# A four-stage convolution kernel: two of its four normalisations made by GpSimd

## The chip, the cores and the metric

The kernel runs on one core of a Trainium2 chip. The metric is the time of one execution on the device, in microseconds. The core has TensorE (matrix products, PE in the profile), VectorE (DVE), ScalarE (ACT), GpSimd (POOL) and SyncE (SP, which only issues transfers here). Each works through its own list of instructions in order. They meet at semaphores.

## The reference

The input is x, 8 images of 16 channels and 128 x 128 points, float32. Four stages run one behind the other, and each adds to x:

```python
x = x + _L0_conv_ref(_gn(x), L0_conv_w_experts, L0_conv_bias, L0_conv_fc_w, L0_conv_fc_b)
x = x + _L1_conv_ref(_gn(x), L1_conv_weight)
x = x + _L2_conv_ref(_gn(x), 8)
x = x + _L3_conv_ref(_gn(x), L3_conv_w1, L3_conv_w2, L3_conv_w3, L3_conv_w4, L3_conv_w5)
```

`_gn` normalises each image in 8 groups of channels: `(g - m) / sqrt(s + 1e-5)`, with mean and variance of the group. Stage 0 is a 3 x 3 convolution with reflected edges, whose kernel is a mixture of three experts; a softmax over the pooled, normalised image gives the weights. Stage 1 takes the absolute value and convolves each channel with one 3 x 3 kernel. Stage 2 is a mean over a box of 17 x 17 points. Stage 3 sums the eight neighbours of each point, then runs five 1 x 1 layers with 64 hidden channels, ELU behind the first four.

## The kernel before

**Layout.** Eight rows times 16 channels lie on the 128 partitions; an image is 16 such row blocks of 128 points, 2048 columns, in four chunks of 512. All images stay in `xs`, and each stage adds into them.

**Numbering.** The code counts the four normalisations from 0. Normalisation 0 writes `y0` for stage 0 (ScalarE, `normal0`, L578 and on: four ACTIVATE with scale and bias, L583, and after every second chunk two copies of edge columns, L588 and L589). Normalisation 1 writes `y1` (ScalarE, `normal1`, L597, two halves). Normalisation 2 writes `y2` (GpSimd, `normal2`, two passes a chunk: a product with the scale, L494, and a sum with the shift, L496). Normalisation 3 writes `y3`, a view of `box_sum` (VectorE, `normal3`, L1035, two TENSOR_SCALAR of 1024 columns). The title of the change counts 0 and 3 as first and third; this text calls normalisation 0 the first and normalisation 3 the third, as it does, and normalisations 1 and 2 "the second" and "the box normalisation".

**Statistics.** VectorE takes them chunk by chunk (L927), merges them (L933, L935), TensorE sums over groups (L677), VectorE makes the variance (L942, L944, L947), and GpSimd makes scale and shift (`scales`, L467 and L470).

**Transfers.** The windows of stages 0 and 1 are shifted copies of `y0` and `y1`, made by transfers in SP's queue (L339 to L359). The stacks of stage 3 hold the neighbour sums and `y3`, laid out for the layers (L373 to L376). The neighbour sums come from GpSimd (`near_sums`, L513 and L517, two additions a chunk).

**Rounds.** After a start-up, round t from 1 to 8 is written out by hand on each engine as 16 slots, 4 for each quarter p of image t-1, one for each ELU layer l. Rounds 2 to 4 are a hardware loop. In slot 4p + l TensorE runs the layer of image t-1 (L751 for the first, L757 for the others, and behind each first layer L764, the last layer of the quarter before). ScalarE makes a RELU (L609) and an EXP (L617) for each of four blocks m, and VectorE joins them (L995). Behind the layer every engine does its part of the earlier stages: stage 2 of image t (VectorE's scans of `y2`, L1028, in slots 1, 2, 3 and 5; TensorE's box matmuls, L701, in slots 2 to 8; evacuations L983), stage 1 of image t+1 (window matmuls L732, slots 9 to 12; evacuations L981), stage 0 of image t+2 (slot 13 into the next round; L978). `normal0(t + 2, ...)` stands on ScalarE in slots 6 to 9, `normal1` in slots 4 and 5, and `normal3(t, ...)` on VectorE in slots 10 and 11. In round 1 some are a slot later. `has(t + 2)` is true in rounds 1 to 5, `has(t)` in rounds 1 to 7.

**GpSimd's order in a round.** `scales(t+1, 1)`, `mix` and `spread` of image t+2 (the mixed kernel), `edges3(t)` (zero columns beside `y3`, L503), `scales(t, 3)`, `near_sums(t)`, `scales(t+3, 0)`, `scales(t+1, 2)`, `normal2(t+1)`.

**SP's order in a round.** Store of image t-2, windows of `y1` of image t+1, windows of `y0` of image t+2, stacks of image t in two halves.

Of the kernel before, what the change touches and what calls it, by code (L numbers as in the profile page):

```python
# [11 lines left out]
ALU = mybir.AluOpType  # L12
# [4 lines left out]
B, C, H, W = 8, 16, 128, 128  # L17
R = 8
K = H // R
P = R * C  # L20
N = K * W
Q = 4
KB = K // Q
# [52 lines left out]
def build(nc, x, w_experts, conv_bias, fc_w, fc_b, w_depth, w1, w2, w3, w4, w5, con_early, con_channel, con_late, out):  # L76
    with ExitStack() as ctx:
# [6 lines left out]
        def sem(name):  # L84
            return ctx.enter_context(nc.semaphore(name))
# [92 lines left out]
        y3_written = sem("y3_written")  # L178
        y3_edges = sem("y3_edges")
        y2_scaled = sem("y2_scaled")  # L180
        box_rows = sem("box_rows")
        near_pairs_done = sem("near_pairs_done")
        near_pairs_first = sem("near_pairs_first")
# [25 lines left out]
        def sample(i, j=None):  # L209

            if j is None:
                return xs[:, bass.ds(i * N, N)]
            return xs[:, bass.ds(i * N + j * CH, CH)]

        def blocks(t, j):
            return t[:, j * KB:(j + 1) * KB, :]
# [68 lines left out]
        def has(i):  # L285

            return not isinstance(i, int) or 0 <= i < B
# [159 lines left out]
        def _(pool):  # L447
# [39 lines left out]
            def normal2(i, c):  # L487
# [7 lines left out]
                pool.wait_ge(y2_scaled, Q * i + c + 1 - Q)  # L495
                pool.tensor_tensor(rows, rows, two, ALU.add).then_inc(y2_written, 1)  # L496

            def edges3(i):

                pool.wait_ge(conv_mm[2], Q * i + Q)  # L500
                pool.nop(nofuse=True)
                for at in (0, W + 1):
                    pool.memset(y3[:, :, at:at + 1], 0.0).then_inc(y3_edges, 1)  # L503

            def near_sums(i, c):

                if c == 0:
                    for h in range(2):
                        pool.wait_ge(stack_in[h], STACK * i)
                pool.wait_ge(y3_edges, 2 * i + 2)  # L510
                pool.wait_ge(y3_written, 2 * i + c // 2 + 1)
                y, o = blocks(y3, c), blocks(near_sum, c)
                pool.tensor_tensor(o, y[:, :, 0:W], y[:, :, 1:W + 1], ALU.add).then_inc(near_pairs_done, 1)  # L513
                pool.wait_ge(near_pairs_done, Q * i + c - 1)
                if isinstance(i, int) and i == 0 and c == 2:
                    pool.wait_ge(near_rows, 2)
                pool.tensor_tensor(o, o, y[:, :, 2:W + 2], ALU.add).then_inc(near_rows, 1)  # L517

            def one(t):
                if has(t + 1):  # L520
                    scales(t + 1, 1)
                if has(t + 2):
                    mix(t + 2)
                    spread(pool, t + 2)
                if has(t):
                    edges3(t)
                    scales(t, 3)
                    for c in range(Q):
                        near_sums(t, c)
                if has(t + 3):  # L530
                    scales(t + 3, 0)
                if has(t + 1):
                    scales(t + 1, 2)
                    for c in range(Q):
                        normal2(t + 1, c)
# [25 lines left out]
        def _(act):  # L561
# [71 lines left out]
            def one(t):  # L633
                first = isinstance(t, int) and t == 1
                for p in range(4):
                    for l in range(LAYERS):
                        at = 4 * p + l
                        elu(t - 1, p, l)
                        if has(t + 1):
                            if at - first in (4, 5):  # L640
                                normal1(t + 1, at - first - 4)
                        if has(t + 2):
                            if at == 5 + first:
                                softmax_exp(t + 2)
                            if at in (6, 7, 8, 9):
                                normal0(t + 2, at - 6)

            for c in range(Q):
                normal0(0, c)
# [224 lines left out]
        def _(dve):  # L874
# [156 lines left out]
            def normal3(i, h):  # L1031
                if h == 0:
                    dve.wait_ge(norm_step[3], i * NORM + NORM)
                rows = slice(h * K // 2, (h + 1) * K // 2)
                dve.tensor_scalar(y3[:, rows, 1:W + 1], sample(i).rearrange("p (k w) -> p k w", w=W)[:, rows, :], st[3][:, 0:1],  # L1035
                                  st[3][:, 1:2], ALU.mult, ALU.add).then_inc(y3_written, 1)

            def normal2_first():

# [6 lines left out]
            def near_first():  # L1046

                normal3(0, 0)
                normal3(0, 1)
                dve.wait_ge(y3_edges, 2)  # L1050
                dve.wait_ge(y3_written, 2)
                for c in range(2):
                    y, o = blocks(y3, c), blocks(near_sum, c)
                    dve.tensor_tensor(o, y[:, :, 0:W], y[:, :, 1:W + 1], ALU.add).then_inc(near_pairs_first, 1)
                    dve.wait_ge(near_pairs_first, c + 1)
                    dve.tensor_tensor(o, o, y[:, :, 2:W + 2], ALU.add).then_inc(near_rows, 1)  # L1056

            def one(t):
                first = isinstance(t, int) and t == 1
                for p in range(4):  # L1060
                    for l in range(LAYERS):
# [36 lines left out]
                        if has(t):  # L1098
# [19 lines left out]
                                merge_stats(t, 3)  # L1118
                            if at == 9:
                                group_var(t, 3)  # L1120
                            if at in (10, 11):
                                normal3(t, at - 10)
                        if has(t + 2):
                            if at == 3 + first:
                                pool_features(t + 2)
# [123 lines left out]
```

## Time and profile before

| | |
|---|---|
| median of three runs | 779.21 us (777.38 to 780.77) |
| the profiled execution | 782.74 us, with a span of 780.0 us |
| TensorE busy | 642.8 us, 82% of the span |
| VectorE busy | 614.4 us, 79% |
| ScalarE busy | 565.8 us, 73% |
| GpSimd busy | 199.7 us, 26% |
| chain that ended last, by engine | TensorE 44%, VectorE 22%, ScalarE 20% |
| ScalarE, L583, 32 chunks of 512 columns | 26.0 us, 831 ns each |
| VectorE, L1035, 1024 columns | 904 ns and 1282 ns each in its two groups |

The profile shows one execution. Busy times of TensorE contain matmuls that wait inside a group, so 82% is not its peak rate. The first 137 us are start-up; then come seven rounds of about 80 us and a shorter last one. A timeline row gives the start from the span's begin, the length, and the idle time of the engine before it with what ended it; rows of like instructions are merged.

### The profile page before, as it was taken

How to read it: one execution, taken by the hardware profiler on the slowest of the kernel's cores; microseconds unless marked ns; L12 is line 12 of the kernel's file. 1: busy time of each engine (PE TensorE's matmuls, PEld its weight loads, DVE VectorE, ACT ScalarE, POOL GpSimd, SP SyncE). 2: the span in 40 equal slices, each digit the busy share in tenths (PEclk: the TensorE clock that was granted, in tenths of full speed). 3: DMA queues.
4: the chain of work that ended last, by engine and by line, in shares of the span. 5: the costliest groups of instructions: out<-in, count | busy, mean ns of one | idle time of the engine just before them, and what ended most of it. 6: DMA issues, size and time to landing. Idle time of an engine off the chain costs nothing.

```text
span 780.0 us, 12570 instructions
## 1 busy us (share of the span) xinstructions
PE 642.8 (82%) x3886; PEld 204.7 (26%) x3886; DVE 614.4 (79%) x1102; ACT 565.8 (73%) x1081; POOL 199.7 (26%) x291
## 2 busy tenths in 40 slices
PE   0242844999989999899989998999899889899992
PEld 0121221333223332333223322332233223222220
DVE  1352775598989898889898998878887898779993
ACT  0112110689888987899889988998798878898882
POOL 1302014402540244023511352025300440140000
PEclk9975876899999999999999999999999999999996
DMA  5759488108875645263624472455340440062002
GB/s 98 137 93 178 105 179 189 38 13 155 180 142 121 149 104 118 54 146 81 152 54 108 109 161 55 110 110 134 83 93 18 111 105 1 0 149 67 1 0 54
DMA packets 69791, 77.10 MB, mean 99 GB/s; under 512 B 7650, under 2 KB 57330, under 8 KB 69746
## 3 DMA queue, kind: packets, MB, share of 16 engines
q1 hardware_dynamic: 65216, 70.72, 41.5%
q10 hardware_dynamic: 4530, 5.82, 4.1%
q8 instruction: 24, 0.39, 0.2%
q14 instruction: 21, 0.17, 0.1%
HBM read 9.14 MB, written 8.39 MB: 22 GB/s over the span
## 4 chain that ended last, share of the span: by engine, by line
PE 44%; DVE 22%; ACT 20%; issue 6%; DMA 5%; SPq 2%; POOL 0%; DVEq 0%; POOLq 0%
PE pz L757 13%; PE pz L751 10%; PE pc L732 9%; ACT u L609 8%; PE pc L701 8%; ACT u L617 7%; DVE g L995 7%; DMA win<-y 3%; DVE u L991 3%; DVE bn L927 3%; ACT u L614 3%; PE po L764 3%; DVE box_sum L1028 2%; DMA xs<-in_x_dram 2%; DVE g_last L995 1%
## 5 line engine op out<-in xcount | busy, mean ns | idle before, releaser
L609 ACT ACTIVATE u<-pz 128x512 f32<-128x512 f32 x472 | 275.0, 599 | 97.9 <-PE pz L751 59.4
L995 DVE SCALAR_TENSOR_TENSOR g<-u,pz 128x512 f32<-128x512 f32 x384 | 252.1, 683 | 62.5 <-ACT u L617 58.9
L757 PE MATMUL pz<-g,wT 64*64 64x512 f32 x1536 | 278.2, 610 | 15.3 <-DVE g L995 12.3
L617 ACT ACTIVATE u<-u 128x512 f32<-128x512 f32 x472 | 287.8, 638 | 1.3
L757 PEld LDWEIGHTS pz<-g,wT 64*64 64x64 f32 x1536 | 73.8, 132 | 195.9 <-issue 194.8
L751 PE MATMUL pz<-stack,wT 96*128 96x512 f32 x256 | 121.8, 615 | 2.6 <-DVE g_last L995 2.2
L732 PE MATMUL pc<-win,t 64*32 64x512 f32 x1392 | 95.4, 650 | 25.4 <-DMA win<-y 13.7
L701 PE MATMUL pc<-box_sum,box_mat 128*128 128x512 f32 x180 | 92.3, 630 | 11.0 <-DVE box_sum L1028 11.0
L927 DVE BATCH_NORM_STATS2 bn<-xs 128x6 f32<-128x512 f32 (+1 forms) x128 | 82.9, 683 | 20.2 <-DMA xs<-in_x_dram 18.3
L467 POOL TENSOR_TENSOR stat<-stat,con 128x1 f32<-128x1 f32 x32 | 22.5, 703 | 272.8 <-DVE stat L947 272.8
L995 DVE SCALAR_TENSOR_TENSOR g_last<-u,pz 128x512 f32<-128x512 f32 x128 | 82.7, 682 | 10.9 <-ACT u L617 9.3
L751 PEld LDWEIGHTS pz<-stack,wT 96*128 96x128 f32 x256 | 46.6, 193 | 72.3 <-issue 72.2
L677 PE MATMUL psm<-stat,con 128*128 128x2 f32 x64 | 13.0, 273 | 56.7 <-DVE stat L935 56.7
L597 ACT ACTIVATE y<-xs,stat 128x1024 f32<-128x1024 f32 (+1 forms) x16 | 19.8, 1247 | 45.6 <-POOL stat L470 45.6
L701 PEld LDWEIGHTS pc<-box_sum,box_mat 128*128 128x128 f32 x180 | 30.6, 192 | 72.2 <-issue 47.0
L732 PEld LDWEIGHTS pc<-win,t 64*32 64x32 f32 x1392 | 24.0, 112 | 88.9 <-issue 88.9
L1028 DVE TENSOR_TENSOR_SCAN box_sum<-y 128x580 f32<-128x580 f32 x32 | 43.2, 1356 | 0.0
L513 POOL TENSOR_TENSOR near_sum<-box_sum 128x512 f32<-128x512 f32 x30 | 31.7, 1058 | 40.4 <-DVE box_sum L1035 40.4
L583 ACT ACTIVATE y<-xs,stat 128x512 f32<-128x512 f32 (+1 forms) x32 | 26.0, 831 | 19.7 <-DMA win<-y 10.0
L517 POOL TENSOR_TENSOR near_sum<-near_sum,box_sum 128x512 f32<-128x512 f32 x30 | 37.1, 1235 | 4.3 <-DVE near_sum L1056 2.0
L764 PE MATMUL po<-g_last,w5T 128*32 128x512 f32 x256 | 34.6, 614 | 2.8 <-DVE g_last L995 2.8
L614 ACT ACTIVATE u<-u 128x512 f32<-128x512 f32 x40 | 25.2, 630 | 10.1 <-DVE u L991 10.1
(87 smaller groups left out, 366.8 us busy)
## 6 DMA issues: line engine op xcount, KB each, us to landing
win<-y SPq DMA_DIRECT2D x56, 260.0 KB, 4.2
win<-y SPq DMA_DIRECT2D x56, 195.0 KB, 4.3
out_dram<-xs SPq DMA_DIRECT2D x8, 1024.0 KB
stack<-box_sum SPq DMA_DIRECT2D x60, 128.0 KB, 3.8
stack<-near_sum SPq DMA_DIRECT2D x30, 256.0 KB, 4.0
xs<-in_x_dram SPq DMA_DIRECT2D x7, 1024.0 KB
stack<-near_sum SPq DMA_DIRECT2D x30, 192.0 KB, 3.4
win<-y ACTq DMA_DIRECT2D x8, 260.0 KB, 7.9
```

The lines of the kernel that those rows point to most:

```text
L517: pool.tensor_tensor(o, o, y[:, :, 2:W + 2], ALU.add).then_inc(near_rows, 1)
L609: act.activation(u[:, m, :], pz[:, m, :], ACT.Relu, scale=-1.0, bias=0.0).then_inc(relu_done, 1)
L614: act.activation(u[:, m, :], u[:, m, :], ACT.Exp).then_inc(exp_done, 1)
L617: act.activation(u[:, m, :], u[:, m, :], ACT.Exp, scale=-1.0).then_inc(exp_done, 1)
L701: mm = pe.matmul(chunk_bank(i, c), box_mat[:, d, :], box_sum[:, c * KB + d:(c + 1) * KB + d, RAD:RAD + W], start=d == 0, stop=d == 2)
L732: last = pe.matmul(pair_banks(i, k, n)[2 * C * m:2 * C * m + 2 * C, h, :], mat[rows, kw, :], blocks(win[m // 2], n + 2 * h)[rows, :, kw:kw ...
L751: pe.matmul(pz[:, m, :], wT[0:6 * C, 0, :], blocks(stack[m], q)[0:6 * C], start=True, stop=True).then_inc(z_mm, 1)
L757: last = pe.matmul(pz[to, m, :], wT[rows, l, rows], g[rows, m, :], start=True, stop=True)
L764: last = pe.matmul(po[32 * m:32 * m + 32, :], w5T[:, m % 2, :], elus(LAYERS - 1)[:, m, :], start=True, stop=True)
L927: dve.bn_stats(bn[k][:, c, :], sample(i, c)).then_inc(stat_step[k], 1)
L995: dve.scalar_tensor_tensor(out=elus(l)[:, m, :], in0=u[:, m, :], scalar=-1.0, in1=pz[:, m, :], op0=ALU.add, op1=ALU.max).then_inc(g_writte ...
L1028: dve.tensor_tensor_scan(own_rows(box_sum, c).rearrange("p k w -> p (k w)"), y2[:, c * n + BOX:(c + 1) * n + BOX], y2[:, c * n:(c + 1) * n ...
```

## The change

GpSimd makes normalisation 0 of images 3 to 7 and normalisation 3 of images 1 to 7, in the form that `normal2` has: for each chunk of 512 columns one TENSOR_TENSOR with the broadcast scale and one with the broadcast shift. ScalarE's `normal0` stays for images 0 to 2 in the start-up and leaves the rounds; VectorE's `normal3` stays for image 0. The new `normal0(t+2)` stands at the head of GpSimd's round, with its edge copies. The new `normal3(t)` alternates with the neighbour sums: two chunks normalised, two summed, and again. The counts of the semaphores follow.

```diff
+            def normal0(i, c):
+                if c == 0:
+                    pool.wait_ge(norm_step[0], i * NORM + NORM)
+                    pool.wait_ge(win0_in, WIN0 * i)
+                rows = blocks(y0, c)[:, :, 1:W + 1]
+                one, two = (st[0][:, n:n + 1].unsqueeze(2).to_broadcast([P, KB, W]) for n in range(2))
+                pool.tensor_tensor(rows, sample(i, c).rearrange("p (k w) -> p k w", w=W), one, ALU.mult).then_inc(y0_scaled, 1)
+                pool.wait_ge(y0_scaled, Q * i + c + 1 - 3 * Q)
+                pool.tensor_tensor(rows, rows, two, ALU.add).then_inc(y0_written, 1)
+                if c % 2:
+                    half = slice((c - 1) * KB, (c + 1) * KB)
+                    pool.wait_ge(y0_written, Y0 * i + 2 * c)
+                    pool.nop(nofuse=True)
+                    pool.tensor_copy(y0[:, half, 0:1], y0[:, half, 2:3]).then_inc(y0_written, 1)
+                    pool.tensor_copy(y0[:, half, W + 1:W + 2], y0[:, half, W - 1:W]).then_inc(y0_written, 1)
+
+            def normal3(i, c):
+                if c == 0:
+                    pool.wait_ge(norm_step[3], i * NORM + NORM)
+                rows = blocks(y3, c)[:, :, 1:W + 1]
+                one, two = (st[3][:, n:n + 1].unsqueeze(2).to_broadcast([P, KB, W]) for n in range(2))
+                pool.tensor_tensor(rows, sample(i, c).rearrange("p (k w) -> p k w", w=W), one, ALU.mult).then_inc(y3_scaled, 1)
+                pool.wait_ge(y3_scaled, Q * i + c + 1 - Q)
+                pool.tensor_tensor(rows, rows, two, ALU.add).then_inc(y3_written, 1)
+
             def near_sums(i, c):
...
-                pool.wait_ge(y3_written, 2 * i + c // 2 + 1)
+                pool.wait_ge(y3_written, Q * i + c + 1)
...
             def one(t):
+                if has(t + 2):
+                    for c in range(Q):
+                        normal0(t + 2, c)
                 if has(t + 1):
                     scales(t + 1, 1)
...
                     scales(t, 3)
-                    for c in range(Q):
-                        near_sums(t, c)
+                    for h in range(2):
+                        for c in (2 * h, 2 * h + 1):
+                            normal3(t, c)
+                        for c in (2 * h, 2 * h + 1):
+                            near_sums(t, c)
...
-                            if at in (6, 7, 8, 9):
-                                normal0(t + 2, at - 6)
...
-                            if at in (10, 11):
-                                normal3(t, at - 10)
```

## Rows read from the trace of the kernel before

**Rows 1.** stretch of loop round 3: span, busy us (instructions) by engine, clock, DMA.

```profile
303.98:385.36 81.38, 75.95 (x486) 24.23 (x485) 72.52 (x129) 71.83 (x140) 26.13 (x37) 1.00 0.45 104
```

**Rows 2.** timeline of ScalarE, rounds 1 and 3: start, us, form [idle before <- releaser].

```profile
179.29 1.11 ACT L609 ACTIVATE u<-pz 128x512 f32<-128x512 f32 x2
...
194.19 1.08 ACT L609 ACTIVATE u<-pz 128x512 f32<-128x512 f32 x2
...
336.89 1.09 ACT L609 ACTIVATE u<-pz 128x512 f32<-128x512 f32 x2
...
346.69 1.08 ACT L609 ACTIVATE u<-pz 128x512 f32<-128x512 f32 x2
...
350.69 0.82 ACT L583 ACTIVATE y<-xs,stat 128x512 f32 x1
351.51 1.08 ACT L609 ACTIVATE u<-pz 128x512 f32<-128x512 f32 x2
...
356.59 1.07 ACT L609 ACTIVATE u<-pz 128x512 f32<-128x512 f32 x2
...
365.90 0.60 ACT L609 ACTIVATE u<-pz 128x512 f32<-128x512 f32 x1 [1.09 <-PE pz L751]
...
369.25 1.16 ACT L617 ACTIVATE u<-u 128x512 f32<-128x512 f32 x2
```

**Rows 3.** timeline of VectorE, round 3.

```profile
316.13 1.35 DVE L1028 TENSOR_TENSOR_SCAN box_sum<-y 128x580 f32<-128x580 f32 x1
...
340.54 1.28 DVE L995 SCALAR_TENSOR_TENSOR g<-u,pz 128x512 f32<-128x512 f32 x2 [0.32 <-ACT u L617]
...
366.93 1.76 DVE L1035 TENSOR_SCALAR box_sum<-xs,stat 128x1024 f32 x1
```

**Rows 4.** chain that ended last, round 3: start us, us, what.

```profile
344.97 3.44 PE pz L751 x8
...
350.46 2.37 PE pz L757 x16
...
353.05 1.95 PE pc L732 x32
...
364.81 1.93 PE pz L751 x4
```

**Rows 5.** timeline of TensorE, rounds 1 and 3.

```profile
181.79 3.96 PE L751 MATMUL pz<-stack,wT 96*128 96x512 f32 x8 [0.52 <-DVE g_last L995]
...
317.54 1.99 PE L701 MATMUL pc<-box_sum,box_mat 128*128 128x512 f32 x4 [0.70 <-DVE box_sum L1028]
```

**Rows 6.** timeline of GpSimd, round 3.

```profile
307.10 1.04 POOL L496 TENSOR_TENSOR y<-y,stat 128x512 f32<-128x512 f32 x1
308.10 1.04 POOL L494 TENSOR_TENSOR y<-xs,stat 128x512 f32<-128x512 f32 x1
309.21 1.04 POOL L496 TENSOR_TENSOR y<-y,stat 128x512 f32<-128x512 f32 x1
326.19 1.49 POOL L467 TENSOR_TENSOR stat<-stat,con 128x1 f32<-128x1 f32 x1 [15.93 <-DVE stat L947]
...
350.58 0.17 POOL L503 MEMSET box_sum<- 128x16 f32 x2 [1.17 <-PE pc L701]
...
363.58 1.04 POOL L513 TENSOR_TENSOR near_sum<-box_sum 128x512 f32<-128x512 f32 x1 [5.36 <-DVE box_sum L1035]
...
366.95 1.18 POOL L517 TENSOR_TENSOR near_sum<-near_sum,box_sum 128x512 f32<-128x512 f32 x1
...
381.86 0.55 POOL L467 TENSOR_TENSOR stat<-stat,con 128x1 f32<-128x1 f32 x1 [7.11 <-DVE stat L947]
```

**Rows 7.** timeline of the DMA queue of SP, round 3.

```profile
376.76 0.52 SPq L373 DMA_DIRECT2D stack<-near_sum  x1
```

**Rows 8.** timeline of VectorE in the start-up, image 0.

```profile
115.30 1.41 DVE L1056 TENSOR_TENSOR near_sum<-near_sum,box_sum 128x512 f32<-128x512 f32 x1
...
117.35 0.69 DVE L1056 TENSOR_TENSOR near_sum<-near_sum,box_sum 128x512 f32<-128x512 f32 x1
```

More of the change, by code:

```diff
@@ L180, in build @@
         y2_scaled = sem("y2_scaled")
+        y3_scaled = sem("y3_scaled")
+        y0_scaled = sem("y0_scaled")
         box_rows = sem("box_rows")
@@ L1035, in normal3 @@
                 dve.tensor_scalar(y3[:, rows, 1:W + 1], sample(i).rearrange("p (k w) -> p k w", w=W)[:, rows, :], st[3][:, 0:1],
-                                  st[3][:, 1:2], ALU.mult, ALU.add).then_inc(y3_written, 1)
+                                  st[3][:, 1:2], ALU.mult, ALU.add).then_inc(y3_written, 2)
             def normal2_first():
@@ L1050, in near_first @@
                 dve.wait_ge(y3_edges, 2)
-                dve.wait_ge(y3_written, 2)
+                dve.wait_ge(y3_written, 4)
                 for c in range(2):
```

## Prediction

> **What bounds the kernel now.** I read the stretch of one round of the loop first (303.98 to 385.36), then the timelines of ScalarE, VectorE and the chain through it, slot by slot, then GpSimd. "Relu n" is the start of ScalarE's first RELU of slot n. A round takes 81.38 us, with TensorE at 75.95 (much of it matmuls that wait inside a group), VectorE 72.52, ScalarE 71.83 and GpSimd 26.13 us busy, TensorE's clock at its upper level, 2.4 GHz (1.00) [rows 1]. No engine is full, so the question is which of them sets each slot.
>
> Slots 6 to 9, where the four first normalisations stand, look bound by ScalarE: it has no idle time between relu 6 at 336.89 and relu 10 at 356.59. A slot without an extra is 4.00 us (346.69 to 350.69); the extras are 9.80 - 8.00 = 1.80 in slots 6 and 7 together (336.89 to 346.69), 0.82 in slot 8 (350.69 to 351.51) and 5.08 - 4.00 = 1.08 in slot 9, with the edge copies [rows 2]. But TensorE has a second path through the same slots. The last join of slot 6 ends at 340.54 + 1.28 = 341.82 [rows 3], 4.93 after relu 6. TensorE then finishes layer 7, does box matmuls, and at 344.97, 3.15 later, starts the first-layer block L751, behind which it has no gap until the first L757 at 350.46 [rows 4]. Relu 9 comes at 351.51, 6.54 after the block began. So relu 9 cannot come before relu 6 + 4.93 + 3.15 + 6.54 = relu 6 + 14.62, whatever ScalarE does between: 336.89 + 14.62 = 351.51, exactly where it is. Two equal paths run side by side, and the change shortens one. Relu 6 follows the second normalisation, which stays.
>
> **First normalisation off ScalarE, rounds 1 to 5.** In a loop round ScalarE gives up 1.80 + 0.82 + 1.08 = 3.7 us. The extras of slots 6, 7 and 8 buy nothing up to relu 9, by the sum above. What is left comes behind it. From the start of an L751 block to its RELU are 1.09 us (364.81 [rows 4] to 365.90 [rows 2]), so with the block at 344.97 relu 8 comes at 346.06, not 346.69: 0.63 earlier. It then runs at the pace of the block, which stretches a slot: in slot 12 the last EXP ends 4.51 after the relu (369.25 + 1.16 - 365.90), against 4.12 where ScalarE is full. So the joins of slot 8, the evacuation behind them and the window matmuls at 353.05 [rows 4], which then set relu 10 (ScalarE alone would allow 351.51 + 4.00 = 355.51), come 0.3 to 0.63 earlier. I take 0.5 for each of rounds 2 to 5, between the two. From there TensorE, the joins and the evacuations follow one another to the round's end, so it stays.
>
> In round 1 the other normalisation and the softmax stand one slot later, in front of the first chunk, and the L751 block at 181.79 waits 0.52 for a join that ScalarE made late [rows 5]. With the first 0.70 gone (as long as in the loop, 0.82 less the overlap), relu 7 moves from 179.29 to 178.6, the block to 181.2, relu 9 to 187.8 (6.6 later), relu 10 to 192.25 (4.4 more, as ScalarE's 4.00 and a wait for the windows), against 194.19 [rows 2]: 1.9 us. Sum: 1.9 + 4 x 0.5 = **3.9 us gained**. Ends: 2 (pacing takes half) and 6.
>
> **Third normalisation off VectorE, rounds 1 to 7: nothing.** It costs VectorE 1.76 in slot 11, where it collides [rows 3], and delays the first joins of slot 12. But the last one waits for ScalarE's last EXP, which ends at 370.41 [rows 2]; that row doesn't move with it. If that cover were gone, it would be worth up to 1.7 a round. On GpSimd the order becomes two chunks normalised, two summed, twice. A chunk costs 1.00 + 1.11 = 2.11 us (307.10, 308.10, 309.21), a sum 2.27 (363.58 to 368.13, two of them). VectorE's statistics are ready at the same time as before, and the scales that follow end near 358.2 (the wait for them is in slot 9), so the first half is ready at 358.5 + 4.2 + 4.5 = 367.2, and was ready at 368.13 (366.95 + 1.18); the second at 376.0 [rows 6]. SP issued the second half's transfers from 376.76 on, when the first half's were out [rows 7], so SP, not GpSimd, sets it before and after. Behind the sums on GpSimd stand the scales of the next images, the nearest asked at 381.86 [rows 6], when GpSimd is free. Cost 0, ends 0 and +0.5 per round. VectorE's tiny operations with two SBUF inputs in slots 9 and 12 now meet GpSimd passes; slack of about 0.4 hides part. Counted at nothing, end 0.6 a round.
>
> **First normalisation on GpSimd: 8 passes and 4 small copies at the head of each round.** They follow the box normalisation, whose last pass ends at 309.21 + 1.04 = 310.25 [rows 6], and need 4 x 2.11 = 8.4 us. The copies are in no row. The nearest are a memset pair of 128x16 at 0.17 (350.58) and a pass over 512 columns, 1.04 [rows 6]; I take 0.2 for each of 128x8, by the first. GpSimd is then busy until about 320. SP starts these windows behind the other windows, as before, so the earlier y0 wins and costs nothing. Behind the passes wait the scales of slot 4, asked at 326.19 [rows 6]: free by then.
>
> But VectorE's first scan runs at 316.13 [rows 3], in the middle of these passes. It has two SBUF inputs, and TensorE waits for it (0.70 us idle at 317.54 [rows 5]); the chain goes through it and its delay reaches the round's end. The trace shows what a collision costs. A two-input L1056 took 1.41 us where its twin took 0.69 [rows 8]; L1035 took 1.76 beside a GpSimd sum [rows 3]; GpSimd's L467, caught by a scan, took 1.49 [rows 6]. Each ends as the other engine's instruction ends, plus its own time. So a scan loses between 0 and 1.04, one pass. The phase repeats in every loop round: chunks 0 and 1 with copies from 310.3 to 315.1, the next pass to 316.1, so the scan meets the seam between two passes and may lose little or a whole one. I take 0.6 in each of the five rounds: **3.0 us lost**, ends 0 and 5.2. The second scan comes when GpSimd is about through: 0, end 1.04 a round.
>
> The Trainium skill (SBUF — State Buffer, Who interferes with whom) says that a VectorE instruction with two SBUF inputs and a GpSimd one that reads SBUF exclude each other for a whole instruction, whoever comes first. It doesn't say whether a waiting scan gets in between two passes that follow back to back: if so the sum is as above, if not it is case 3.
>
> **Sum.** 782.7 us in the profiled execution (span 780.0 and 2.7 around it) - 3.9 + 3.0 = 781.8. That execution is 3.5 above the median of the runs, 779.2; the median after is 779.2 - 0.9 = **778.3**. A measurement of this kernel can tell about 0.5%, 3.9 us, from no change.
>
> **The cases.** (1) As forecast, 0.60. With the ends of its terms: 775 to 781.
>
> (2) ScalarE's time comes back, 0.15. The TensorE path is shorter than I read, since matmul groups contain waiting. For it: ScalarE has no idle time in slots 6 to 9. Against: the path ends to the hundredth where relu 9 is. All of it would be 5 x 3.7 = 18.5, less 3.0: 763.7; half of it 773.
>
> (3) The scan is kept out for longer, 0.17: slower. A pass can start before the one ahead has ended (308.10 against 307.10 + 1.04 [rows 6]); if the scan can't get in there it waits two, 2.1 us, and the second scan one. Up to 3.1 x 5 = 15.6 - 3.9: 790.9. It decides from 1.6 us a round on, where 8.0 - 3.9 = 4.1 is lost: 783.3. For it: no scan in this trace has met a queue of passes. Against: L1056 and L1035 were let in after one instruction.
>
> (4) GpSimd is late with the third normalisation, 0.08. The next round's first block waits for the stacks. Against: GpSimd goes from 26 to 44 busy of 81 us, and the first half is no later. If a stack came 1 us late in each of seven rounds: 785. The Trainium skill (GPSIMD Engine Reference, Engine selection) advises VectorE for such work, GpSimd being about two times slower with two inputs; by that rule this case would be the likely one, while the rows give 1.5 times (1.04 against 0.69) and a free engine.
>
> **Numbers.** The range takes case 1 whole, the near half of case 2 and case 3 to its deciding point: 773.5 to 783.5. Faster by over 0.5% (below 775.3): most of case 2 and the low edge of case 1, 0.20. Slower by over 0.5%: most of cases 3 and 4, 0.17. Within: 0.63.
>
> **What would show it.** Right: ScalarE idle, released by TensorE, for over 2 us a round in slots 6 to 9; relu 9 still 14.6 after relu 6; the first scan of rounds 1 to 5 at 1.4 to 2.4 us, the others as now; rounds of 81.0 to 82. Wrong: relu 6 to relu 9 well under 14.6 (case 2); the first scan over 2.5 or the second over 2 (case 3); TensorE waiting for a stack transfer (case 4).

## The result, and the profile after

The changed kernel takes **782.9 us** in the median (781.58 to 784.78, five runs) against 779.21 of the kernel before (777.38 to 780.77), a ratio of 1.0056 with a 95% interval of 1.0033 to 1.0079. It is slower, by 2.6 to 6.2 us, where I had forecast 0.9 us faster. A repetition gave 1.0068 (1.0032 to 1.0103). Two slow executions of the kernel before (785.6 and 1947 us) are left out of the ratios of this text.

The page of the profile after (span 779.0, execution 781.58 us): busy time by engine, the chain by line, and three groups (count, busy us, mean ns of one, idle time ahead and its main releaser):

```profile
PE 637.5 (82%) x3886; PEld 202.6 (26%) x3886; DVE 607.5 (78%) x1088; ACT 551.5 (71%) x1041; POOL 304.4 (39%) x407
...
PE pz L790 14%; PE pz L784 10%; PE pc L765 9%; PE pc L734 9%; ACT u L644 6%; DVE g L1028 6%; ACT u L652 5%; DMA win<-y 4%; DVE u L1024 3%; DVE box_sum L1061 3%; PE po L797 3%; ACT u L649 3%; DVE bn L960 2%; DMA xs<-in_x_dram 2%; SPq L341 2%
...
L765 PE MATMUL pc<-win,t 64*32 64x512 f32 x1392 | 96.2, 656 | 27.0 <-DMA win<-y 16.0
...
L1061 DVE TENSOR_TENSOR_SCAN box_sum<-y 128x580 f32<-128x580 f32 x32 | 47.1, 1479 | 0.0
```

The work has moved: ScalarE is busy 14.3 us less, VectorE 6.9 less, GpSimd 104.7 more. In the changed kernel L784 is the old L751, L790 the old L757, L765 the old L732 (window matmuls), L734 the old L701 (box matmuls), L1061 the old L1028 (scan), L644 the old L609 (RELU), L1028 the old L995 (join), L1014 the old L981; L507 and L509 are the two passes of the new first normalisation.

First the round of the loop, as [rows 1]; then ScalarE in slots 6 to 10, as [rows 2]:

```profile
303.69:385.31 81.62, 75.33 (x491) 24.20 (x485) 71.71 (x127) 69.02 (x132) 44.14 (x58) 1.00 0.47 103
```

```profile
337.51 1.09 ACT L644 ACTIVATE u<-pz 128x512 f32<-128x512 f32 x2
...
346.49 0.60 ACT L644 ACTIVATE u<-pz 128x512 f32<-128x512 f32 x1 [0.74 <-PE pz L784]
347.35 0.60 ACT L644 ACTIVATE u<-pz 128x512 f32<-128x512 f32 x1 [0.26 <-PE pz L784]
...
352.14 1.09 ACT L644 ACTIVATE u<-pz 128x512 f32<-128x512 f32 x2 [1.14 <-PE pz L790]
...
356.55 1.09 ACT L644 ACTIVATE u<-pz 128x512 f32<-128x512 f32 x2 [0.28 <-PE pz L790]
```

Relu 6 to relu 9 are 352.14 - 337.51 = 14.63 us, and ScalarE, once without a gap here, waits 2.42 us for TensorE. Relu 10 comes 19.04 after relu 6, against 19.70 before. The path through TensorE that the prediction read is there, to the hundredth.

Now the first scan of the same round, on VectorE, then two passes of GpSimd and TensorE's box matmuls; it answers to [rows 3] and [rows 5]:

```profile
315.92 2.19 DVE L1061 TENSOR_TENSOR_SCAN box_sum<-y 128x580 f32<-128x580 f32 x1
...
315.84 1.04 POOL L509 TENSOR_TENSOR y<-y,stat 128x512 f32<-128x512 f32 x1
316.84 2.10 POOL L507 TENSOR_TENSOR y<-xs,stat 128x512 f32<-128x512 f32 x1
...
318.16 1.99 PE L734 MATMUL pc<-box_sum,box_mat 128*128 128x512 f32 x4 [1.55 <-DVE box_sum L1061]
```

The pass at 315.84 began 0.08 us before the scan was due. The scan lost 0.84 (2.19 against 1.35), GpSimd's next pass, which was queued right behind, lost 1.06 (2.10 against 1.04), and TensorE waits 1.55 where it waited 0.70. Gain and loss nearly cancel in a loop round: 81.60 against 81.37. Most of the loss is elsewhere, in **round 1**, where two waits of TensorE are each followed by matmuls that run slow. TensorE's timeline, then stretches of 2 us there (columns as in [rows 1]; the third figure from the end is the granted clock):

```profile
150.00 3.16 PE L734 MATMUL pc<-box_sum,box_mat 128*128 128x512 f32 x4 [2.21 <-DVE box_sum L1061]
...
208.73 3.56 PE L765 MATMUL pc<-win,t 64*32 64x512 f32 x32 [3.45 <-DMA win<-y]
```

```profile
150.00:152.00 2.00, 2.00 (x3) 0.82 (x4) 2.00 (x4) 0.37 (x1) 1.92 (x3) 0.65 0.00 0
152.00:154.00 2.00, 2.00 (x7) 0.31 (x9) 2.00 (x4) 0.00 (x0) 1.13 (x3) 0.50 0.00 0
154.00:156.00 2.00, 2.00 (x18) 0.66 (x11) 0.68 (x1) 1.34 (x3) 0.00 (x0) 0.99 0.00 0
208.00:210.00 2.00, 1.27 (x16) 0.51 (x24) 2.00 (x5) 0.50 (x1) 1.83 (x3) 0.66 1.11 183
210.00:212.00 2.00, 2.00 (x24) 0.25 (x8) 1.07 (x3) 0.00 (x0) 0.00 (x1) 0.50 1.04 161
212.00:214.00 2.00, 2.00 (x24) 0.51 (x16) 0.00 (x0) 0.66 (x2) 0.00 (x0) 0.99 1.15 210
```

The wait of 3.45 us is for the shifted windows of the first normalised tensor of image 3, in slot 13. In the trace of before the box matmuls wait 1.52 us, and the window matmuls 0.72, for VectorE:

```profile
154.66 1.97 PE L701 MATMUL pc<-box_sum,box_mat 128*128 128x512 f32 x4 [1.52 <-DVE box_sum L1028]
...
210.75 1.95 PE L732 MATMUL pc<-win,t 64*32 64x512 f32 x32 [0.72 <-DVE xs L981]
```

Behind both waits the clock is at its lower level, 1.2 GHz (0.50), and L734 takes 3.16 us in place of 1.97, L765 3.56 in place of 1.95. Before, the clock is 1.00 in these stretches.

### The profile page after: what moved, and what is told of

It reads as the page before. It is cut to its first block, busy times and chain, and to the rows that moved or that the text cites. A ratio compares the mean times of both kernels' runs of the same rounds, so it can differ in the third digit from the quotient of the medians.

```text
span 779.0 us, 12664 instructions
## 1 busy us (share of the span) xinstructions
PE 637.5 (82%) x3886; PEld 202.6 (26%) x3886; DVE 607.5 (78%) x1088; ACT 551.5 (71%) x1041; POOL 304.4 (39%) x407
## 4 chain that ended last, share of the span: by engine, by line
PE 47%; DVE 20%; ACT 14%; DMA 6%; issue 6%; SPq 3%; ACTq 1%; POOL 0%; DVEq 0%; POOLq 0%
PE pz L790 14%; PE pz L784 10%; PE pc L765 9%; PE pc L734 9%; ACT u L644 6%; DVE g L1028 6%; ACT u L652 5%; DMA win<-y 4%; DVE u L1024 3%; DVE box_sum L1061 3%; PE po L797 3%; ACT u L649 3%; DVE bn L960 2%; DMA xs<-in_x_dram 2%; SPq L341 2%
## 5 line engine op out<-in xcount | busy, mean ns | idle before, releaser
L644 ACT ACTIVATE u<-pz 128x512 f32<-128x512 f32 x472 | 275.6, 598 | 113.6 <-PE pz L784 57.4
L1028 DVE SCALAR_TENSOR_TENSOR g<-u,pz 128x512 f32<-128x512 f32 x384 | 251.4, 682 | 69.2 <-ACT u L652 66.0
L790 PE MATMUL pz<-g,wT 64*64 64x512 f32 x1536 | 274.4, 608 | 15.9 <-DVE g L1028 13.0
L790 PEld LDWEIGHTS pz<-g,wT 64*64 64x64 f32 x1536 | 73.2, 132 | 194.7 <-issue 193.8
L784 PE MATMUL pz<-stack,wT 96*128 96x512 f32 x256 | 121.1, 612 | 2.1 <-DVE g_last L1028 1.7
L765 PE MATMUL pc<-win,t 64*32 64x512 f32 x1392 | 96.2, 656 | 27.0 <-DMA win<-y 16.0
L734 PE MATMUL pc<-box_sum,box_mat 128*128 128x512 f32 x180 | 92.1, 628 | 14.1 <-DVE box_sum L1061 14.1
L1028 DVE SCALAR_TENSOR_TENSOR g_last<-u,pz 128x512 f32<-128x512 f32 x128 | 83.4, 681 | 15.0 <-ACT u L652 13.8
L784 PEld LDWEIGHTS pz<-stack,wT 96*128 96x128 f32 x256 | 45.9, 191 | 71.5 <-issue 71.4
L734 PEld LDWEIGHTS pc<-box_sum,box_mat 128*128 128x128 f32 x180 | 30.1, 189 | 74.7 <-issue 48.0
L765 PEld LDWEIGHTS pc<-win,t 64*32 64x32 f32 x1392 | 24.3, 113 | 90.5 <-issue 90.4
L1061 DVE TENSOR_TENSOR_SCAN box_sum<-y 128x580 f32<-128x580 f32 x32 | 47.1, 1479 | 0.0
L480 POOL TENSOR_SCALAR wmix<-wc,route 128x144 f32<-128x144 f32 x8 | 5.2, 653 | 92.6 <-DVE route L1000 92.6
L546 POOL TENSOR_TENSOR near_sum<-near_sum,box_sum 128x512 f32<-128x512 f32 x30 | 35.5, 1183 | 4.3 <-DVE near_sum L1089 2.0
```

The source lines that it names most:

```text
L644: act.activation(u[:, m, :], pz[:, m, :], ACT.Relu, scale=-1.0, bias=0.0).then_inc(relu_done, 1)
L734: mm = pe.matmul(chunk_bank(i, c), box_mat[:, d, :], box_sum[:, c * KB + d:(c + 1) * KB + d, RAD:RAD + W], start=d == 0, stop=d == 2)
L765: last = pe.matmul(pair_banks(i, k, n)[2 * C * m:2 * C * m + 2 * C, h, :], mat[rows, kw, :], blocks(win[m // 2], n + 2 * h)[rows, :, kw:kw ...
L784: pe.matmul(pz[:, m, :], wT[0:6 * C, 0, :], blocks(stack[m], q)[0:6 * C], start=True, stop=True).then_inc(z_mm, 1)
L790: last = pe.matmul(pz[to, m, :], wT[rows, l, rows], g[rows, m, :], start=True, stop=True)
L1028: dve.scalar_tensor_tensor(out=elus(l)[:, m, :], in0=u[:, m, :], scalar=-1.0, in1=pz[:, m, :], op0=ALU.add, op1=ALU.max).then_inc(g_writte ...
```

## The experiments

Theory A: the change costs a scan that waits for a GpSimd pass, and a wait for round 1's windows, and gains ScalarE's share. Rivals: the third normalisation on GpSimd is what costs; the clock or the scan alone makes the loss; ScalarE gives more back than I read. All runs stand in one table. A round is counted from the first L751 (L784) of slot 0 to the next, in the kernel's own profiled execution. Round 1 is given without the 1.0 us by which its first matmul block is longer in some executions, of either kernel (6.37 against 5.37 us; 1.4 us in after_n0_mid). Every row of rounds is one execution. "Windows" is TensorE's wait for them, in us, in slot 13 of round 1, or "none" where it waits 0.72 for VectorE.

| kernel | round 1 | round 3 | round 5 | first scan, round 3 | windows | ratio, 95% interval |
|---|---|---|---|---|---|---|
| before | 84.7 | 81.37 | 81.03 | 1.35 | none | 1 |
| before_again | 84.7 | 81.39 | 81.03 | 1.35 | none | 0.9994 (0.9960, 1.0027) |
| after | 89.7 | 81.62 | 81.11 | 2.19 | 3.45 | 1.0056 (1.0033, 1.0079) |
| after_again | 88.8 | 81.56 | 81.08 | 2.16 | 2.56 | 1.0068 (1.0032, 1.0103) |
| n0_only | 88.4 | 81.60 | 81.43 | 2.19 | 2.13 | 1.0027 (1.0003, 1.0051) |
| n3_only | 84.9 | 81.36 | 81.01 | 1.35 | 0.95 | 0.9999 (0.9979, 1.0020) |
| after_n0_mid | 83.7 | 80.74 | 80.27 | 1.35 | 1.16 | 0.9986 (0.9957, 1.0015) |
| after_pad | 84.9 | 80.82 | 80.28 | 1.41 | 1.90 | 1.0008 (0.9979, 1.0038) |
| before_y0_left_out | 85.3 | 80.74 | 80.29 | 1.35 | 2.51 | 0.9969 (0.9941, 0.9997) |
| after_load_late | 85.5 | 81.60 | 81.10 | 2.18 | none | 1.0104 (1.0072, 1.0135) |
| after_load_early | 85.5 | 81.62 | 81.13 | 2.18 | none | 1.0020 (0.9998, 1.0042) |
| before_load_early | 84.7 | 81.37 | 81.02 | 1.35 | none | 1.0001 (0.9980, 1.0023) |
| mid_loads_early | 94.5 | 80.79 | 80.29 | 1.35 | 8.55 in slot 9 | 1.0108 (1.0083, 1.0133) |
| mid_load5_early | 83.3 | 80.79 | 80.28 | 1.35 | none | **0.9928 (0.9902, 0.9955)** |

### Each part alone

**n0_only** keeps the third normalisation on VectorE:

```diff
-                    for h in range(2):
-                        for c in (2 * h, 2 * h + 1):
-                            normal3(t, c)
-                        for c in (2 * h, 2 * h + 1):
-                            near_sums(t, c)
+                    for c in range(Q):
+                        near_sums(t, c)
...
+                            if at in (10, 11):
+                                normal3(t, at - 10)
```

> Normalisation 0 on GpSimd as in the changed kernel, normalisation 3 back on VectorE. Theory W (windows): in round 1 of the changed kernel TensorE waits 3.45 us for the windows of image 3 because the first half of the stacks is sent 5.5 us earlier and shares the transfers; with normalisation 3 on VectorE the stacks go later, the wait shrinks to under 1 us and the time falls to about 779 (the changed kernel 782.9, the kernel before 779.2). Theory S (scan): only the collisions of the first scan cost, they stay (2.2 us a scan in rounds 2 to 4 against 1.36), and the time stays at 782 to 783.

**n3_only** keeps the first normalisation on ScalarE:

```diff
-                if has(t + 2):
-                    for c in range(Q):
-                        normal0(t + 2, c)
...
+                            if at in (6, 7, 8, 9):
+                                normal0(t + 2, at - 6)
```

> Normalisation 3 on GpSimd alone, ScalarE keeps normalisation 0. By the prediction it is worth nothing: 779.2, within 1 us, since the last join of slot 12 waits for ScalarE's last EXP. Theory W: the stacks go earlier by about 1 us, but slot 13 is reached as late as before, so TensorE does not wait for windows in round 1: 779 to 780. Theory T (third normalisation at fault: late stacks or tiny operations held up in slots 9 and 12): 782 to 783, the whole loss.

n0_only has the long scans, the slow round 1 and the window wait, and 1.0027; n3_only has rounds 2 to 5 to 0.03 us as before, round 1 0.2 us longer, and 0.9999 (0.9979, 1.0020). Alone the third normalisation is worth nothing, and the first carries the loss. Theory W of n0_only missed: it expected a window wait under 1 us and 779, and the wait is 2.13. It is shorter than the 2.56 and 3.45 of the changed kernel, so the earlier stacks may have a part in it. Whether the third normalisation adds a little to the first one's loss (1.0027 against 1.0056 and 1.0068) can't be told, as the intervals overlap.

### The scan

**after_n0_mid** lets GpSimd do the first normalisation after the scales of slot 4, behind the scans:

```diff
-                if has(t + 2):
-                    for c in range(Q):
-                        normal0(t + 2, c)
                 if has(t + 1):
                     scales(t + 1, 1)
                 if has(t + 2):
+                    for c in range(Q):
+                        normal0(t + 2, c)
                     mix(t + 2)
```

> The changed kernel, with normalisation 0 one place later in GpSimd's round, behind the scales that are asked in slot 4; the passes then run from about 328.5 to 338 of round 3, clear of the first three scans, and may meet the fourth (slot 5, 337.5). Theory S: first scan back to 1.36 us, 0.8 us less in each of rounds 2 to 5, 3.2 in all; in round 1 TensorE's 2.2 us of idle time and its half clock behind it go too, but if theory W holds as well that gain runs into the wait for windows. So 779.5 by both, 778 by S alone, 782.9 if only W is at work.

The first scan is back at 1.35 us and a loop round falls from 81.60 to 80.74 us, so the collision costs 0.8 to 0.9 us a round, all of which reaches the round's end. Round 1 falls by much more, from 89.7 and 88.8 to 83.7: without the scan's delay the box matmuls there wait 1.52 us again and run at a clock of 1.00, and of the wait for the windows 1.16 us are left.

**after_pad** leaves everything where it is and only shifts the phase:

```diff
+        pad = sb("pad", [P, 8, 1])
...
+                    pool.nop(nofuse=True)
+                    pool.tensor_copy(pad[:, :, 0:1], y1[:, 0:8, 0:1]).then_inc(padded, 1)
+                    pool.wait_ge(padded, i - 2)
                 rows = blocks(y0, c)[:, :, 1:W + 1]
```

> The changed kernel with one copy of 128 x 8 to a tile of its own, and a wait for it, at the head of GpSimd's round, so that GpSimd's passes come 0.2 to 0.3 us later. In the changed kernel the first scan was ready 0.08 us after a pass of 1.04 us had begun, and waited 0.83 us for its end. Theory A (VectorE's scan and GpSimd's passes keep each other out, and whoever comes second waits for the end of the other's instruction): the scan now meets the seam between two passes or the last 0.2 us of one, and takes 1.4 to 1.6 us in place of 2.19; rounds 2 to 4 fall from 81.6 to 80.8 to 81.0 us, and the time by 2 to 3 us if round 1 follows. Theory B (the scan is slowed in proportion to what GpSimd does beside it, wherever it begins): it stays at 2.0 to 2.3 us and the rounds at 81.6.

VectorE and GpSimd in round 3 of after_pad:

```profile
318.85 1.41 DVE L1066 TENSOR_TENSOR_SCAN box_sum<-y 128x580 f32<-128x580 f32 x1
...
318.00 1.04 POOL L512 TENSOR_TENSOR y<-xs,stat 128x512 f32<-128x512 f32 x1
319.12 1.98 POOL L514 TENSOR_TENSOR y<-y,stat 128x512 f32<-128x512 f32 x1
```

The scan is due 0.19 us before the pass ends (318.00 + 1.04 - 318.85), is let in at the seam, and takes 1.41. GpSimd's next pass, though queued back to back, waits for it and takes 1.98. So a small shift of the phase is worth 0.8 us a round, and a scan slowed in proportion is excluded (Theory B expected 2.0 to 2.3). The time was expected to fall by 2 to 3 us; the ratios fell by 3.7 to 4.7 us (1.0008 against 1.0056 and 1.0068), but their intervals overlap, and the rounds carry the verdict. In round 1 the shift frees the first scan (1.36 us) but lets the second meet a pass (1.80), and this run still waits 1.90 us for the windows.

### ScalarE's share alone

**before_y0_left_out** is the kernel before in which ScalarE normalises one column of each block of points in place of all and makes no copies of edge columns; the first normalised tensor of images 3 to 7, and so stage 0 of them, is left out in effect.

```diff
-                                normal0(t + 2, at - 6)
+                                normal0_small(t + 2, at - 6)
...
+                act.activation(blocks(y0, c)[:, :, 1:2], sample(i, c).rearrange("p (k w) -> p k w", w=W)[:, :, 0:1], ACT.Identity,
+                               bias=st[0][:, 1:2], scale=st[0][:, 0:1]).then_inc(y0_written, 3 if c % 2 else 1)
```

> The kernel before in which ScalarE normalises only one column of 8 samples in place of each chunk's 512 columns (images 3 to 7 therefore have no right first normalised tensor): ScalarE is rid of the work as in the change, and GpSimd has none of it, so that the scan is alone. Theory A (rounds 2 to 5 gain 0.6 to 0.75 us from ScalarE's release and no more, whatever GpSimd does): rounds 2 to 4 at 80.7 to 80.8 us and round 5 at 80.3, as after_n0_mid. Theory B (more of ScalarE's 5.2 us a round comes back, and GpSimd's passes cost the rest): rounds 2 to 4 at 79.5 us or less.

```profile
301.32:382.06 80.74, 75.31 (x492) 24.07 (x485) 72.34 (x129) 69.94 (x136) 26.20 (x38) 1.00 0.46 105
...
208.76 1.95 PE L739 MATMUL pc<-win,t 64*32 64x512 f32 x32 [2.51 <-DMA win<-y]
```

ScalarE is busy 69.94 us of this round, 71.83 before and 69.02 in the changed kernel, so two thirds of its work there are gone. Even with no work in its place, the release gives 0.63 us in this round and 0.74 in round 5, as in after_n0_mid, and not 3.7. And the second row is the key to round 1: with GpSimd doing nothing new and the scan at 1.35, TensorE still waits 2.51 us for the windows, and round 1 is 0.6 us longer than before. What was gained ahead of slot 13, 1.2 us, is taken back there.

### Round 1's windows

The next kernels move the load of an image (1 MB), which in round 1 lies between the windows of `y1` and those of `y0` in SP's queue. **after_load_late** puts the load of image 5 behind the stacks, **after_load_early** puts it at the head of SP's round 1, **before_load_early** does that to the kernel before:

```diff
             def one(t):
+                if isinstance(t, int) and t == 1:
+                    sp.wait_ge(x_loaded, loaded(4))
+                    load(5)
...
                 if first:
-                    sp.wait_ge(x_loaded, loaded(4))
-                    load(5)
```

> The changed kernel, with the load of image 5 (1 MB, in SP's queue ahead of the windows of image 3 in round 1) put behind the stacks of that round. Theory W: the windows of image 3 land some 4 us earlier, the wait of 3.45 us and the 1.6 us that TensorE then loses at half clock go, 777.5 to 779. Theory S: 782.9, within 1.

> The changed kernel with the load of image 5 (1 MB) moved from the middle of round 1's transfers to its head, where in the changed kernel's trace the DMA engines have nothing to move. Theory A (of the 3.9 us that round 1 lost, some 3.5 are the wait for the windows of y0 at 208.73 and the slow clock behind it, and the load is what pushes these windows back): no wait of TensorE on a y0 window in round 1, round 1 at 86 us in place of 89.7, all later rounds as in the changed kernel (81.6), the time 4 to 5 us below the changed kernel's, 778 to 779.5. Theory B (the round lost its time to the scan and to the clock behind it at 150 us, and the windows would have been late without the load as well): round 1 stays at 88 to 90 us and the time at 781.5 to 784. After_load_late took this load out as well but put two others in the way of round 2; here no load lies in any round's windows that did not lie there before.

> The kernel before with the same move of the load, as the control. TensorE waited there 0.72 us on VectorE ahead of the middle of round 1, not on a window, so Theory A expects no change: 778.5 to 779.5, round 1 at 85.0 to 85.7 us. If the move were a gain in itself, whatever the normalisations do, this would fall by 3 us or more as well.

SP's queue in round 1 of the changed kernel, and of mid_load5_early (below), which has the load early too:

```profile
178.82 1.34 SPq L361 DMA_DIRECT2D win<-y  x2
180.20 0.72 SPq L386 DMA_DIRECT2D xs<-in_x_dram  x1
181.03 10.10 SPq L341 DMA_DIRECT2D win<-y  x5
```

```profile
178.72 1.26 SPq L361 DMA_DIRECT2D win<-y  x2
180.08 3.52 SPq L341 DMA_DIRECT2D win<-y  x5
```

Behind the load SP needs 10.10 us to issue five transfers that take it 3.52 without it. With the load early, slot 13 is as it was before, the wait for the windows gone:

```profile
211.15 1.95 PE L765 MATMUL pc<-win,t 64*32 64x512 f32 x32 [0.72 <-DVE xs L1014]
```

Round 1 falls to 85.5, and the ratio from 1.0056 and 1.0068 to 1.0020 (0.9998, 1.0042), while the kernel before gains nothing from the same move: 1.0001 (0.9980, 1.0023), round 1 at 84.7. Round 1 fell as expected (to 86), by 3.3 to 4.2 us. The whole time was expected to fall by 4 to 5 us and fell by 2.8 to 3.7 by the ratios, whose intervals overlap, so that they alone show no gain.

after_load_late was a miss. Round 1 was mended, but the loads of images 5, 6 and 7 then stood in a chain ahead of round 2's windows, as the code has a wait for each load before the next is issued; in slot 9 of round 2 TensorE waited for windows of `y1`, and the round took 88.58 us:

```profile
279.36 3.67 PE L764 MATMUL pc<-win,t 64*32 64x512 f32 x32 [5.15 <-DMA win<-y]
```

**mid_loads_early** joins after_n0_mid with all three loads at the head of round 1.

> The changed kernel with the first normalisation behind the second's scales in GpSimd's round, as in after_n0_mid, and the loads of images 5, 6 and 7 at the head of round 1. after_n0_mid gave 0.9986 of the kernel before, with round 1 at 85.1 us and a window wait of 1.16 us left in it. Theory A: that wait goes, round 1 at 84 to 84.3 us, rounds 2 to 4 at 80.7, the time 1 us below after_n0_mid, 776 to 777.5, a ratio of 0.996 to 0.998. Theory B (TensorE's round 1 is set by something else than the windows): the same as after_n0_mid, 0.998 to 0.999. Against both: three loads in a chain could be in the way of the first stacks and windows of round 1, which a wait there would show.

A second miss of the same kind: SP then issued the last load at 170.2 us, just ahead of the windows of `y1` at 171.5, and TensorE waited for these:

```profile
196.05 3.67 PE L763 MATMUL pc<-win,t 64*32 64x512 f32 x32 [8.55 <-DMA win<-y]
```

**mid_load5_early** moves only the load of image 5.

> after_n0_mid with only the load of image 5 at the head of round 1, as in after_load_early, where it took round 1's window wait away; the loads of images 6 and 7 stay behind the stacks, since all three at the head made TensorE wait 8.55 us for windows at 196 us. Theory A (the two costs of the change are the scan beside GpSimd's passes and round 1's windows, and they are separate): no window wait, round 1 at 84 to 84.5 us, rounds 2 to 4 at 80.7, the sum of rounds 1 to 5 at 406.5 to 407, which is 4 us under the kernel before; the measured ratio between 0.994 and 0.998. Rival: what such kernels gain in the rounds, their start-up or last rounds give back (after_n0_mid's rounds were 3.3 us shorter in its profile than before's and its median only 1.1 us lower): then the rounds are as said and the ratio stays at 0.998 to 1.000.

```profile
298.47:379.26 80.79, 75.34 (x492) 24.17 (x485) 70.94 (x127) 69.03 (x132) 44.00 (x58) 1.00 0.48 104
...
205.89 1.95 PE L764 MATMUL pc<-win,t 64*32 64x512 f32 x32 [0.72 <-DVE xs L1013]
```

774.27 us (773.41 to 777.14), 0.9928 (0.9902, 0.9955) of the kernel before: the best of all, 5.6 us faster than before by the ratio, with round 1 at 83.3 and rounds 2 to 4 at 80.8. Rounds 1 to 5 take 405.9 us, 4.0 less than before. The ratio is a little beyond the expectation (0.994 to 0.998).

Each of the two costs can be taken out, but they are not separate, as Theory A had it. Round 1 takes 89.7 and 88.8 us with both, 85.5 with the load early, 83.7 with the passes moved, 83.3 with both mended. Moving the load is worth 3.3 to 4.2 us where the first scan's delay stands, and 0.4 where the passes are moved as well; moving the passes is worth 5.1 to 6.0 us with the load in its old place and 2.2 with it early. Against 83.3 the windows cost 0.4 to 2.0 us in the kernels without that delay (after_n0_mid, after_pad, before_y0_left_out), so the delay makes the rest of the 3.3 to 4.2.

### Repetitions

> The kernel before once more, unchanged, for a second profile of it beside the others: how far do the start-up (136.8 us in the first) and round 1 (85.7) repeat. Rounds 2 to 5 should repeat within 0.05 us. If round 1 depends on how the start-up went and not on the kernel, it will move by a microsecond or more here.

> The changed kernel once more, unchanged. If the loss sits in round 1 and belongs to the change, round 1 is 88 to 90 us again, with a wait on a window of y0 and a slow matmul group behind it; if it belonged to that one execution, whose start-up was 4 us shorter, round 1 is at 85 to 86.5 us. The ratio should repeat at 1.003 to 1.008.

Rounds 2 to 5 repeat within 0.06 us and round 1's wait on the windows comes back, so the loss belongs to the change. What doesn't repeat: the start of round 1 lies between 132.5 and 141.0 us in the fourteen profiles, its first matmul block takes 5.4 us or a microsecond more, and from the block of slot 8 to that of slot 12 round 7 takes 17.5 or 18.3 to 18.4 us, in the changed kernel as in others. The last is the clock, in stretches of 2 us of before and of after:

```profile
674.50:676.50 2.00, 2.00 (x12) 0.64 (x8) 1.49 (x5) 1.56 (x4) 0.36 (x1) 0.56 0.00 0
...
674.50:676.50 2.00, 2.00 (x16) 0.67 (x12) 1.73 (x5) 2.00 (x5) 0.04 (x1) 1.00 0.00 0
```

Ahead of it TensorE waits 1.45 us in all fourteen profiles; the clock falls in eight of them, and not in the other six.

## Why the prediction was wrong

Two terms failed: the scan, sized at 3.0 us and measured at 5.5, and the windows of round 1, put at nothing and measured at 3.3 to 4.2 us. The median of 782.9 us lies within the stated range of 773.5 to 783.5, but at the slow end, which was drawn for a case that did not occur (3), so that is luck. All that was named as a sign of case 1 came true: ScalarE idle for 2.42 us, relu 9 at 14.63, the first scan at 2.19, loop rounds at 81.6. The signs were drawn up for a loop round, and round 1 is where the time went.

**ScalarE's release: right, and its size too.** Relu 9 stays 14.63 behind relu 6; ScalarE waits 2.42 us in slots 6 to 10. The term was 0.5 in each of rounds 2 to 5 and 1.9 in round 1, 3.9 in sum. Measured: 0.62 in rounds 2 to 4 (81.38 to between 80.73 and 80.77), 0.74 in round 5, and in round 1, where nothing else disturbs it, 84.7 to 83.3 = 1.4: 4.0.

**Third normalisation: right.** Worth 0 (n3_only). GpSimd's first pass starts at 358.86 and the last sum is through when the next scales start at 376.39, as said (376.0), and SP issues the second half's transfers from 376.63 on, against 376.76 before:

```profile
358.86 1.05 POOL L530 TENSOR_TENSOR box_sum<-xs,stat 128x512 f32<-128x512 f32 x1 [0.19 <-POOL stat L472]
...
376.39 0.55 POOL L469 TENSOR_TENSOR stat<-stat,con 128x1 f32<-128x1 f32 x1
```

The copies took 0.20 us each, as taken. Case 4 did not occur: in the rounds TensorE never waits for a stack. The Trainium skill (GPSIMD Engine Reference, Engine selection) advises against GpSimd for such work; for this normalisation its slower passes cost nothing (0.9999), since it had the time.

**The scan: right mechanism, sized too low.** I took 0.6 a round, for a seam that is met or missed. It is missed in each of the five rounds, by 0.08 us in round 3, as the phase repeats, and costs 0.8 to 0.9 a round, as after_n0_mid and after_pad show. In round 1 it costs 2.2 (after_load_early against mid_load5_early, 85.5 to 83.3): TensorE's idle time ahead of the box matmuls grows from 1.52 to 2.21 us, and then they run at the lower clock, 3.16 in place of 1.97. The term was 3.0 for five rounds, with 5.2 as its upper end; it measures 2.2 + 4 x 0.83 = 5.5. What it lacked is round 1, where a delay of 0.7 us brought the clock down. The Trainium skill (SBUF — State Buffer, Who interferes with whom) says whoever issues first holds the shared ports for its whole instruction. The trace agrees within 0.12 us: the scan, 1.35 us long alone, ends 1.23 after the end of the GpSimd pass that had begun before it (315.92 + 2.19 against 315.84 + 1.04). The question that I left open with it, whether a scan gets in between two passes that are queued back to back, is answered by the changed kernel itself, where the pass behind the scan took 2.10, and by after_pad: yes. So case 3 is out; its bound of 1.6 us a round was not reached.

**The step that failed as a whole: "SP starts these windows behind the other windows, as before, so the earlier y0 wins and costs nothing."** It looked at when the windows' source is ready, and asked only whether an earlier source helps. It did not ask when the windows land and how near TensorE is to them. In round 1 there was little to spare. Worked out from the timelines and, for the landing of the last of the 14 windows that the matmuls wait for, from the transfers' semaphore events in the traces; in us from the start of slot 0, the time by which the first block is longer taken off as above:

| kernel | SP's first issue of `y1` windows | last `y0` window landed | TensorE comes to slot 13's window matmuls | they start | what it waited for |
|---|---|---|---|---|---|
| before | 35.5 | 70.8 | 72.2 | 72.9 | VectorE |
| before_again | 35.5 | 71.2 | 72.2 | 72.9 | VectorE |
| before_y0_left_out | 35.5 | 73.3 | 71.0 | 73.5 | windows |
| n3_only | 35.5 | 72.9 | 72.2 | 73.1 | windows |
| after_n0_mid | 35.5 | 71.6 | 70.7 | 71.9 | windows |
| after_pad | 36.0 | 72.8 | 71.2 | 73.1 | windows |
| after | 37.5 | 76.0 | 72.8 | 76.3 | windows |
| after_again | 37.4 | 75.1 | 72.8 | 75.4 | windows |
| n0_only | 37.5 | 74.8 | 72.9 | 75.0 | windows |
| after_load_early | 37.6 | 61.1 | 73.0 | 73.7 | VectorE |
| mid_load5_early | 35.5 | 59.2 | 70.8 | 71.5 | VectorE |

In the kernel before the windows had landed 1.0 to 1.4 us before TensorE came: that was the slack. Without the load ahead of them they land 12 to 15 us earlier. Two things follow. What TensorE gains in slots 6 to 12 of round 1 ends in a wait (before_y0_left_out: 1.2 us earlier there, 0.6 later behind). And the scan's delay with the slow clock behind it, 1.9 us, moves all that follows in the round, the second normalisation (`y1`) too, thus the transfers of `y1` and all transfers behind them. Together with a slower landing (below) the windows are there at 75 to 76. The wait of 2.6 to 3.5 us brings the clock down once more, 0.9 to 1.6 us. This costs 89.7 or 88.8 less 85.5, so 3.3 to 4.2 us, and no term of the sum had it.

With the terms put right: - 4.0 + 5.5 + (3.3 to 4.2) = 4.8 to 5.7 us slower, by the rounds. Rounds 1 to 5 of the repeated profiles differ by 4.6 (414.5 against 409.9). The medians say 3.7, and 4.2 on the repetition. The ratios say 4.4 and 5.3. With the scan alone put right the sum would have been - 4.0 + 5.5 = 1.5 us slower, so the low price of the scan by itself loses the sign, and the unpriced term makes most of the size. The sum asked of each engine what is late next, and not of the transfers of round 1.

**Left open.** Why the windows land later behind their first issue in other kernels than in the one before: 35.3 and 35.7 us in its two profiles, 36.1 to 38.5 in the seven others that have the load in its old place, 38.5 and 37.7 in the changed kernel. In all seven the first stack is issued sooner, 30.4 to 31.9 us behind that issue against 32.6 and 33.2, so that stacks and windows may be in each other's way; but among the seven the order does not hold (after_n0_mid: 30.4, and landed after 36.1), and no run moves the stacks alone. Whether bandwidth or the place in the queue makes the load's delay was not tried. And why mid_load5_early is 0.9928 and after_n0_mid 0.9986 (0.9957, 1.0015), though their rounds 1 to 5 (405.9 and 406.2 us, against 409.9 before) differ by 0.3 us: the start-up's spread may hide it.

## What to carry to other kernels

When an edit shortens a path, look up for each round, the unlike first one above all, when the transfers land that the path meets next; a wait shown as "0.7 us on VectorE" does not say that a transfer was long there, only that it was there by then. A two-input VectorE instruction on the critical path and GpSimd passes that run back to back cost up to one pass in each meeting, and since the phase repeats in a loop, it is worth placing the passes in a stretch without such instructions rather than trusting the average. An instruction that is 0.7 us late can cost several times that in an unlike round, through the transfers and the clock: here 5.1 to 6.0 us in round 1. A rearrangement that loses as a whole may hold a gain: price its parts apart, mend what they collide with, and measure again.

## What the runs showed of the hardware

TensorE's clock drops in a tuned kernel after short waits. Behind idle times of 2.20 to 2.38 us ahead of round 1's box matmuls (five profiles), of 2.13 to 3.45 us ahead of slot 13 (three) and of 5.15 and 8.55 us ahead of slot 9 (one each), the granted clock fell from 1.00 to 0.50, the next matmul group took up to 1.7 us longer, and the clock was back at 1.00 within 6 us of that group's start. It is not the length of the wait alone: before_y0_left_out waited 2.51 us and its group took 1.95, at a clock of 1.00. In round 7 the clock fell behind a wait of 1.45 us in eight profiles of fourteen. n0_only waited 2.13 and its group took 2.60:

```profile
211.40 2.60 PE L762 MATMUL pc<-win,t 64*32 64x512 f32 x32 [2.13 <-DMA win<-y]
```

A stall of one engine by 0.7 to 0.8 us can so cost 1.9 us on TensorE, where it lengthens a wait that was already there (1.52 to 2.21), and nothing more where the wait was short (0.70 to 1.55, clock 1.00).
